# Context chunks of batches 1 to 3 transposed by DMA instead of by TensorE and ScalarE

**Profiler page.** One profiled execution on the slowest core, in us unless ns is written; L12 is line 12 of the kernel. 1 busy time (PEld: TensorE's weight loads), 2 busy tenths in 40 slices (PEclk: granted clock), 3 DMA queues, 4 the chain that ended last, 5 costly groups with the idle time before them and its releaser, 6 DMA issues.

```text
span 593.1 us, 7851 instructions
## 1 busy us (share of the span) xinstructions
PE 535.1 (90%) x2571; PEld 252.7 (43%) x2586; DVE 392.9 (66%) x1122; ACT 242.5 (41%) x355; POOL 201.9 (34%) x238
## 2 busy tenths in 40 slices
PE   0359979779999999999999999999999999999983
PEld 0124434334544444444444444444444444444431
DVE  6977888788775677768474777776666747463311
ACT  4686884553524242343433332344333343322210
POOL 2431052443714135534414134735132131402020
PEclk9999999999999999999999999999999999999997
DMA  8624432012212312112123121121212212020101
GB/s 299 251 88 141 165 102 28 18 28 59 49 28 70 90 36 55 36 40 50 27 59 102 45 47 27 45 45 36 54 35 43 48 27 64 9 54 10 45 0 44
DMA packets 61752, 37.08 MB, mean 63 GB/s; under 512 B 49168, under 2 KB 49680, under 8 KB 61712
## 3 DMA queue, kind: packets, MB, share of 16 engines
q1 hardware_dynamic: 61712, 36.59, 23.3%
HBM read 20.72 MB, written 4.19 MB: 42 GB/s over the span
## 4 chain that ended last, share of the span: by engine, by line
PE 72%; DVE 9%; issue 3%; ACT 2%; POOL 1%; DMA 0%; POOLq 0%; DVEq 0%; SPq 0%
PE up L982 29%; PE gate L982 29%; PE even L1012 10%; PE odd L964 2%; DVE part L1296 1%; DVE x L1204 1%; PE odd L904 1%; DVE before L1243 1%; DVE gate_up L1367 1%; DVE down_lo L1367 1%; POOL hid L562 0%; DVE ctx_m L1126 0%; PE even L904 0%; DMA hT_hi<-hs_hi 0%; PE up L935 0%
## 5 line engine op out<-in xcount | busy, mean ns | idle before, releaser
L982 PE MATMUL up<-gate_up,zT_hi 128*128 128x512 f16 x600 | 178.5, 379 | 2.8 <-DVE y_out L1334 2.1
L982 PE MATMUL gate<-gate_up,zT_hi 128*128 128x512 f16 x600 | 178.4, 379 | 0.1
L705 ACT ACTIVATE silu<-gate,w_back 128x512 f32<-128x512 f32 x75 | 51.6, 687 | 174.8 <-PE gate L982 173.9
L982 PE MATMUL up<-gate_up,zT_lo 128*128 128x512 f16 x300 | 113.7, 379 | 0.0
L982 PE MATMUL gate<-gate_up,zT_lo 128*128 128x512 f16 x300 | 113.7, 379 | 0.0
L1296 DVE SCALAR_TENSOR_TENSOR part<-up,coef,silu 128x256 f32<-128x256 f32 x128 | 55.9, 479 | 54.7 <-PE up L982 46.2
L562 POOL TENSOR_TENSOR hid<-hid,part 128x256 f32<-128x256 f32 x48 | 34.9, 727 | 152.1 <-DVE part L1296 152.1
L982 PEld LDWEIGHTS gate<-gate_up,zT_hi 128*128 128x128 f16 x600 | 58.5, 100 | 65.7 <-issue 0.6
L982 PEld LDWEIGHTS up<-gate_up,zT_hi 128*128 128x128 f16 x600 | 57.5, 98 | 62.6
L546 POOL TENSOR_TENSOR gain<-var,minus_half 128x1 f32<-128x1 f32 x16 | 11.3, 705 | 131.8 <-DVE neg_mean L1218 131.8
L982 PEld LDWEIGHTS up<-gate_up,zT_lo 128*128 128x128 f16 x300 | 29.3, 98 | 35.4
(11 more groups left out here) (176 smaller groups left out, 793.1 us busy)
## 6 DMA issues: line engine op xcount, KB each, us to landing
ctx_in<-in_ctx SPq DMA_DIRECT2D x16, 256.0 KB, 3.7
x_in<-in_x SPq DMA_DIRECT2D x16, 256.0 KB, 2.9
out<-y_out SPq DMA_DIRECT2D x16, 256.0 KB, 2.2
stage<-in_L_ffn_w_gate SPq DMA_DIRECT2D x2, 1024.0 KB, 7.5
stage<-in_L_ffn_w_up SPq DMA_DIRECT2D x2, 1024.0 KB, 5.0
stage<-in_L_ffn_shared_w_gate SPq DMA_DIRECT2D x1, 1024.0 KB, 7.7
stage<-in_L_ffn_shared_w_up SPq DMA_DIRECT2D x1, 1024.0 KB, 8.8
ctx_qT<-in_L_ffn_w_up SPq DMA_DIRECT2D x1, 1024.0 KB, 12.1
```

Of the source, the lines that this page charges most:

```text
L705: nc.scalar.activation(silu[:, k % 2, :], gate_ps[k % 2][:], ACT.Silu, scale=w_back[:, n:n + 1] if t else 1.0 / LN_GAIN).then_inc(silu_don ...
L982: mm = nc.tensor.matmul(ps[:], zT[a][:, t % 2, kc, :], wgu[:, n - 1 + i, w, kc, :], start=(m == 0), stop=(m == 3 * KC - 1))
```

**Timings so far.**

- median of 3 runs: 595.44 us (594.39 to 595.62)
- the profiled execution: 594.92 us, span 593.1 us
- TensorE busy: 535.1 us (90%), 2571 matmuls
- VectorE busy: 392.9 us (66%)
- ScalarE busy: 242.5 us (41%)
- GpSimd busy: 201.9 us (34%)
- mean granted TensorE clock: 0.994 of full speed
- DMA: mean 63 GB/s, queue q1 23.3% of 16 engines' span

**Task.**

```
xq = quant_dequant_act_1x128(layernorm(x))
cq = quant_dequant_weight_128x128(ctx_2048)
x  = x + einsum('emk,enk->emn', xq, cq)
xt = layernorm(x)
probs = softmax(xt @ w_router); top 4 of 128
basis = silu(xt @ w_gate) * (xt @ w_up)          # 8 x 256 columns
mixed = mix[top4] over the 8 basis groups; out = (mixed @ w_down) * coeff
out  += silu(xt @ shared_w_gate) * (xt @ shared_w_up) @ shared_w_down
return x + out
```

**Modification.** The chunks of batches 1 to 3 (4 to 15) are no longer transposed by TensorE and copied by ScalarE. SP issues one DMA transposition for each, from `ctx_q` straight into the chunk's place in `ctx_qT`, in the same iterations; some ahead of `turn_z`, the others between `turn_z` and `turn_x`. GpSimd's rounding waits for the DMA that reads its buffer, and the first attention matmul of tiles 4 to 15 waits for the two semaphores of these DMAs. Batch 0 stays as it was.

```diff
+            def turn_ctx(c):
+                b, k = c // NB, c % NB
+                if c == NB:
+                    wait_ready(sp, DOWN)
+                sp.wait_ge(ctx_round_pool, CTX_ROUNDS * (c - 1))
+                sp.dma_start_transpose(ctx_qT[:, b, :, k * P:(k + 1) * P], ctx_q[:, c % 2, :]).then_inc(ctxT_in[c % 2], 16)
...
                 if t >= 2:
                     store(t - 1)
+                early, late = ctx_turns(t)
+                if t % NB == 2 and t > 2:
+                    early, late = late[:1], late[1:]
+                for c in early:
+                    turn_ctx(c)
                 if 2 <= t + 1 < TILES:
                     turn_z(t + 1)
+                for c in late:
+                    turn_ctx(c)
                 if 3 <= t + 2 < TILES:
                     turn_x(t + 2)
...
-                if c >= 2:
+                if c >= NB + 2:
+                    pool.wait_ge(ctxT_in[c % 2], 16 * ((c - NB) // 2))
+                elif c >= NB:
                     pool.wait_ge(turned0, turn_of(HI, "ctx", c - 2) + 1)
...
-                for c in early[:1]:
-                    keep_ctx(c)
-                for c in late[:1]:
-                    if t % NB == 1:
-                        keep_ctx(c)
...
-                    pe.wait_ge(kept0, turn_of(HI, "ctx", t // NB * NB + NB - 1) + 1)
+                    if t >= NB:
+                        for i in range(2):
+                            pe.wait_ge(ctxT_in[i], 8 * NB * (t // NB))
+                    else:
+                        pe.wait_ge(kept0, turn_of(HI, "ctx", NB - 1) + 1)
...
-                if early:
-                    pair(t, 1, {5: lambda: turn_ctx(early[0])})
-                elif late and t % NB == 2:
-                    pair(t, 1, {7: lambda: turn_ctx(late[0])})
-                else:
-                    pair(t, 1)
+                pair(t, 1)
...
-                if late and t % NB == 2 and t > 2:
-                    second[4] = lambda: turn_ctx(late[1])
-                elif early:
-                    second[3] = lambda: turn_ctx(early[1])
-                    third[1] = lambda: turn_ctx(late[0])
-                    third[6] = lambda: turn_ctx(late[1])
-                elif late:
-                    second[4] = lambda: turn_ctx(late[0])
-                    third[3] = lambda: turn_ctx(late[1])
```

More of the change, by code:

```diff
@@ L247, in build @@
         xT_in = sem("xT_in")
+        ctxT_in = [sem(f"ctxT_in{i}") for i in range(2)]
         zT_in = [sem("zT_hi_in"), sem("zT_lo_in")]
@@ L299, in uses0 @@
                 front = t + 1 < TILES
[L300 to L304, removed]
+                out += [("coef", t)] + [("weight", t + 1)] * front
             return out
@@ L639, in keep_ctx @@
                 act.wait_ge(turned0, turn_of(HI, "ctx", c) + 1)
-                if c == NB:
-                    wait_ready(act, DOWN)
                 nc.scalar.copy(ctx_qT[:, b, :, k * P:(k + 1) * P],
@@ L768, in _ @@
                 front, ahead = t + 1 < TILES, t + 2 < TILES
-                early, late = ctx_turns(t)
                 if t == 1:
@@ L784, in _ @@
                     norm1(t + 2)
-                if t % NB == 2 and t > 2:
-                    for c in late[:1]:
-                        keep_ctx(c)
                 silus(t, 1)
@@ L790, in _ @@
                     split_w(DOWN)
-                for c in early[:1]:
-                    keep_ctx(c)
-                for c in late[:1]:
-                    if t % NB == 1:
[L795 to L798, removed]
-                silus(t, 2)
[L800 to L804, removed]
+                silus(t, 2)
                 if front:
@@ L809, in _ @@
                     scale_ctx(NB + 1)
-                if t == 2:
-                    keep_ctx(late[0])
                 silus(t, 3)
-                if t == 2:
-                    keep_ctx(late[1])
                 if t == 1:
```

**Outcome.** Run time went down by 0.69%.

The kernel after took 591.25 us (median of 5 runs, 590.11 to 592.16), the kernel before beside it 595.44 (594.39 to 595.95): a ratio of 0.9931, 95% interval 0.9913 to 0.9948, that is 3.1 to 5.2 us less. Forecast: 591.4. The profiled execution took 590.11, span 588.1.

What follows compares the result with a forecast made beforehand. The prediction took TensorE's back-to-back matmuls to bound the kernel, with a beat of 31.56 us per tile. Freed slots of 2.64 and a shorter stall of 1.14 sum to 3.78, giving 591.4 us, range 590.8 to 592.1, widened to 590.0 to 593.6.

Steps and rivals of the forecast that it cites:

- TensorE's slots: Tiles 2, 5, 6, 9 and 10: 12 chunks of 0.22 us leave TensorE, 2.64 us, all on the path.
- ScalarE's copy and the stall: Tile 6's down projection, again for batch 3: stall falls from 0.91 to 0.34 us, gaining 0.57 twice, 1.14.
- Sum: Whole kernel: 2.64 + 1.14 = 3.78 us gained, time taken as 591.4 us.
- The added waits and transfers: First attention matmul of 12 tiles, wait bounds 0 to 2.6 us, taken as 0; chunks behind z also cost 0.
- Rival 1: Tile 6's down projection, again for batch 3: whole stall goes, gain 4.46, 590.5 to 591.0 us; chance 0.17.
- Rival 2: Tile 6's down projection, again for batch 3: whole stall stays, gain 2.64 alone, 592.3 to 592.8 us; chance 0.15.
- Rival 4: TensorE: freed slots turn into waiting for VectorE elsewhere, so nothing is gained, 595 us; chance 0.06.
- SP's queue: Chunks ahead of z hold SP 1.25 us each; z lands 1.3 us before routing in tile 2, 1.9 in 6 and 10.
- Rival 3: Routing in tiles 2, 6, 10 waits for z behind chunks; gain gone at 3.5 us per chunk, 601 at 5.0; chance 0.07.
- The rule of the three transpose paths: Speaks against the change: an estimated 5.2 us of transfer per chunk; by the DMA figure alone an estimated 602.

Runs made afterwards that it cites:

- experiment 1: Kernel before with the 12 DMA transpositions added, TensorE's transposes kept and ScalarE's copies sent to a spare tile: 595.14 us against 595.0 for before, ratio 1.0004.
- experiment 2: Kernel before, all transposes on TensorE, with ScalarE's copies of chunks 9 and 13 moved behind the tile's last silu: 594.17 us, ratio 0.9989 to before.
- experiment 3: Kernel after with four TensorE transposes of a constant put back at each of the 12 old places, read by nobody: 594.28 us, ratio 0.9991.
- experiment 5: Kernel after with GpSimd rounding chunks 10 and 14 later, with 11 and 15, and SP turning them behind z: 590.74 us, ratio 0.9931.
- experiment 4: Kernel after, unchanged, run again beside the other experiments on one chip: 591.1 us, ratio 0.9936.
- the last set: Later runs of the later-rounding kernel (591.07 us) beside the unchanged kernel after (591.18), with the kernel that transposes the last hidden activations on TensorE (589.04).
- experiment 6: Kernel after with three more DMA transpositions of a constant ahead of z's in iterations 2, 6 and 10: 599.73 us, ratio 1.0091.
- experiment 7: Kernel after with all chunks turned ahead of z on SP, none behind: 609.35 us, ratio 1.0242.
- experiment 8: Later-rounding kernel with the last tile's hidden activations transposed by TensorE and copied by ScalarE, not by DMA: 589.04 us, ratio 0.9891; its base 591.07.

**Why the prediction was right, point by point.**

*TensorE's slots*, forecast 2.64. By beats: 0.89 in tile 2 (32.46 in before and in experiments 1 and 2, 31.57 in after), 0.88 in tiles 5 and 6 and 0.90 in tiles 9 and 10 (experiment 3): 2.67.

*ScalarE's copy and the stall*, forecast 0.57 per batch, 0.34 left. Measured 0.52 and 0.51 (experiment 2), 0.40 left. The path from combine to the end of the attention step is 266.89 + 1.11 - 256.40 = 11.60 us against a forecast of 11.61; the missing 0.06 lies between VectorE's end and TensorE's start, and the sum left it out. Experiment 5 shows the other half of that step: with the rounding out of the way, the rest of the stall is gone. That one GpSimd instruction is enough to hold the mask from 0.43 to 1.38 fits "SBUF — State Buffer" of the Trainium skill, section "SBUF: two separate sides" (the port pair is locked, not shared).

*Sum.* 2.67 + 1.03 = 3.70 of the forecast 3.78, and the stretches of tiles 2, 5, 6, 9 and 10 in before and after differ by 0.89 + 1.41 + 1.41 = 3.71. So the terms hold one by one. That the median came within 0.2 us of the forecast is in part luck: the runs of after lie 2 us apart. The rest of the 5.0 between the two spans is 1.13 ahead of tile 2, shown to be chance by experiment 4, and about 0.2 in the last down projection.

*The added waits and transfers*, taken at 0: experiment 1, no difference beyond 0.8 us.

*Rivals 1, 2 and 4.* The stall went from 0.91 to 0.40, neither away nor left whole, and experiment 3 shows that the slots freed were time on the path.

*SP's queue.* Tile 2 was right: z lands at 150.06 + 2.5 = 152.56, 1.26 ahead of routing (forecast 1.3). In tiles 6 and 10 the forecast margin of 1.9 was too large: one of z's two issues took 2.09 and 2.36 instead of 1.25, and with z landed at 279.9 and 407.45, for routing at 281.02 and 408.21, 1.1 and 0.76 were left. It cost nothing, since it stayed above zero. The same happened in tile 6 in the profiles of experiment 4 and of the last set (1.93 and 2.16); why is open. In before and in experiment 2, which have none of the new transfers, no issue of z took over 1.28.

*Rival 3*, the slower side, failed on its price, not on its mechanism: a chunk holds the queue for 1.2 us, not for the 3.5 at which the gain would be gone. Experiments 6 and 7 are that rival with the price paid. Its formula also left out the clock behind a long wait, so by experiment 7 its 601 would have been too low.

*The rule of the three transpose paths.* The Trainium skill ("VectorE: DVE Perf Modes", section "The three transpose paths") gives 390 ns on TensorE against 1309 by DMA per block, which points the other way. Here a block cost 55 ns of TensorE's time, and four together landed by DMA in 2.4 us that nobody waited for.

**What to carry to other kernels.**

Price a transposition by what waits for it: on a full TensorE each slot counted, and a DMA of 2.4 us was free because it landed early; where TensorE stood idle anyway (experiment 8), its own transposes were the quicker route. When work goes onto an in-order queue, look at who stands behind it and by how much it is early, and put an issue that must wait behind those that needn't. A small copy can cost more by what is queued behind its wait than by its length.

**What the runs showed that was not expected.**

A wait of TensorE cost more than itself. Behind the waits of 4.14 and 3.13 us of experiment 7 matmuls ran at the lower clock. In experiment 6, with waits of 2.6 to 2.9, four of six runs took 599.2 to 599.8 us at a mean clock of 0.986 to 0.989, two took 603.7 and 605.7 at 0.976 and 0.977: the same program, by the mean clock with and without a lower clock. The profile shown is the slowest of them. Its clock fell to 0.66 over the 5 us behind the waits of 2.64 and 2.77, and stayed at 1.00 behind the longest, 2.92: the length of the wait alone doesn't decide it.

The end of the run pays the same price in all twelve profiles. Behind 7.5 us without TensorE work (4.6 in experiment 8, ahead of its transposes) the last down projection starts with matmuls 0.43 us apart, at a granted clock of 0.50 in after, and takes 5.4 to 6.9 us where the others take 3.88.

A shorter dip stands ahead of tile 2 in the profile of after (slots of 0.43 us from 114.6 to 123.4, granted clock 0.83 in the 10 us windows there), not in that of before. It isn't the change: experiment 2's profile, with all transposes on TensorE, has one too (0.83 from 110 to 120). It cost nothing visible: the chain there lies on VectorE, and of all profiles after is the first to reach tile 2.

Issues of a DMA transposition on SP usually take 1.2 to 1.3 us and now and then 1.4 to 2.4, often in the same place of the program in several runs.
